# Casting six gate and up chunks and one block of x ahead of the first feed-forward phase

### Which function is being tuned?

```python
def attn(x, w_qkv, w_out, alpha, beta):      # x: (16, 2048, 1024) f32
    q, k, v = split(x @ w_qkv)                # 16 heads of 64
    q, k = elu(q) + 1, elu(k) + 1
    outs = []
    for d in (clip(sigmoid(alpha), 1e-8), clip(sigmoid(beta), 1e-8)):   # decay per head
        kv = scan(k * v, d)                   # out[t] = d * out[t-1] + in[t]
        ks = scan(k, d)
        outs.append(q * kv / clip(sum(q * ks, heads' columns), 1e-6))
    return concat(outs) @ w_out               # 2048 -> 1024

def ffn(x, w_gate, w_up, w_down):             # int32 weights in -127..127, scale 1/127
    return (silu(x @ (w_gate / 127).T) * (x @ (w_up / 127).T)) @ (w_down / 127).T   # 1024 -> 3072 -> 1024

x = layernorm(x + attn(x))
x = layernorm(x + ffn(x))
```

### What was edited?

Chunks 3, 4 and 5 of gate and up in the first pass get places of their own: four in ring slots 0 to 7, whose `w` weights of the first pass have been used, and two (up 4 and up 5) in the part of `hbuf` that held the k and q projections of the second pass. Their casts, in the order g3, u4, u3, g4, g5, u5, are issued after those of the first pass's `w`, and behind them the cast of the third block of x. Chunks 6, 7, 8 then go into the three slots as chunks 0, 1, 2 leave them; chunks 9 to 11 follow as before. The ring's 14 loads for the second pass are issued together, at `g13`; before, 8 were issued at `g3` and 6 at `g13`. VectorE waits for the store of up 4 before `h12` and of up 5 before `h20`. The stores are spread anew.

```diff
+def early(M):
+    return 3 <= M < 6
+def gu_before(M):
+    return M - 6 if 6 <= M < 9 else M - 3
...
+    def gu_home(kind, M):
+        if not early(M):
+            buf = wg_buf if kind == "g" else wu_buf
+            return buf[:, M % 3 * 2048:M % 3 * 2048 + 2048]
+        if kind == "u" and M > 3:
+            o = 6144 + (0 if M == 4 else 4096)
+            return hbuf[:, o:o + 2048]
+        o = (0, 4096, 6144)[M - 3] if kind == "g" else 2048
+        return ring[:, o:o + 2048]
...
# SyncE: load_ring
+            if W_STEPS <= n < W_STEPS + NR0:
+                kind2, M = (("g", 3), ("u", 3), ("g", 4), ("g", 5))[
+                    (n - W_STEPS) // 2]
+                s.wait_ge(p_g if kind2 == "g" else p_u, 2 * M + 2)
+                gu_kept(s, kind2, M)
...
# SyncE: after each second unit of the g phase
-                if sg or m:
-                    store_gu("g", sg * NCK + m + 2)
-                    store_gu("u", sg * NCK + m + 2)
-                if sg == 0 and m == 1:
-                    for n in range(W_STEPS, W_STEPS + NR0):
-                        load_ring(n)
+                if sg == 0 and m == 0:
+                    store_gu("u", 4)
+                    store_gu("g", 3)
+                    store_gu("u", 3)
+                elif sg == 0 and m == 1:
+                    store_gu("g", 4)
+                    store_gu("g", 5)
+                    store_gu("u", 5)
+                elif sg == 0 and (m < 5 or 8 <= m < 11):
+                    store_gu("g", m + (4 if m < 5 else 1))
+                    store_gu("u", m + (4 if m < 5 else 1))
                 if sg == 0 and m == 6:
-                    for n in range(W_STEPS + NR0, W_STEPS + NR):
+                    for n in range(W_STEPS, W_STEPS + NR):
                         load_ring(n)
...
# GpSimd: cast_gu
-                g.wait_ge(used, 2 * (M - 2))
-                if gu_stored(kind, M - 3):
-                    gu_kept(g, kind, (M - 3) % NCK)
+                g.wait_ge(used, 2 * (gu_before(M) + 1))
+                if gu_stored(kind, gu_before(M)):
+                    gu_kept(g, kind, gu_before(M) % NCK)
...
+        def cast_early(kind, M):
+            if kind == "u" and M == 4:
+                g.wait_ge(a_k, NPR + 2)
+            elif kind == "u" and M == 5:
+                g.wait_ge(a_q, NPR + 2)
+            else:
+                n = NJ + (2 if kind == "u" else (0, 4, 6)[M - 3])
+                g.wait_ge(p_ring, n + 2)
+                ring_stored(g, n)
+                ring_stored(g, n + 1)
+            g.dma_start(out=gu_home(kind, M),
+                        in_=(wg_in if kind == "g" else wu_in)[M]).then_inc(
+                            c_wq[early_no(kind, M)], 16)
...
# GpSimd: the order of the casts
             if kind == "w":
                 for j in range(6 if sg == 0 and a == 0 else 0, NJ):
                     cast_ring(ring_next(w_step(sg, a, j)))
+                if sg == 0:
+                    for early_kind, M in (("g", 3), ("u", 4), ("u", 3),
+                                          ("g", 4), ("g", 5), ("u", 5)):
+                        cast_early(early_kind, M)
+                    cast_x(2)
...
             elif kind == "g" and a % 2 == 1:
-                M = sg * NCK + a // 2 + 3
-                cast_gu("g", M)
-                cast_gu("u", M)
-                if sg == 0 and a == 5:
-                    cast_x(2)
+                m = a // 2
+                M = sg * NCK + m + (6 if sg == 0 and m < 3 else 3)
+                if sg or not 3 <= m < 6:
+                    cast_gu("g", M)
+                    cast_gu("u", M)
...
# VectorE: h
+                if sg == 0 and a == 12:
+                    gu_kept(v, "u", 4)
+                elif sg == 0 and a == 20:
+                    gu_kept(v, "u", 5)
```

More of the change, by code:

```diff
@@ L219, in live, with early_no @@
     return idx - min(max(idx - NPR, 0), NHELD)
+def early(M):
+    return 3 <= M < 6
+def early_no(kind, M):
+    return M - 3 + (3 if kind == "u" else 0)
+def gu_before(M):
+    return M - 6 if 6 <= M < 9 else M - 3
 def gu_loads(kind, M):
-    return 16 * sum(gu_cast(kind, k) == gu_cast(kind, M)
+    return 16 * sum(gu_cast(kind, k) == gu_cast(kind, M) and not early(k)
                     for k in range(M % 3, M + 1, 3))
 def gu_stores(kind, M):
-    return 16 * sum(gu_stored(kind, k) for k in range(M % 3, M + 1, 3))
+    return 16 * sum(gu_stored(kind, k) and not early(k)
+                    for k in range(M % 3, M + 1, 3))
 def ring_stores(n):
@@ L453, in gu_landed @@
     def gu_landed(eng, kind, M):
+        if early(M):
+            eng.wait_ge(c_wq[early_no(kind, M)], 32)
+            return
         if kind == "g":
@@ L476, in gu_kept @@
         M = (g_last(m) if kind == "g" else u_last(m)) * NCK + m
+        if early(M):
+            eng.wait_ge(st_wq[early_no(kind, M)], 32)
+            return
         eng.wait_ge((st_wg if kind == "g" else st_wu)[m % 3],
@@ L580, in store_gu @@
                 return
-            slot = M % 3
-            buf, dst, st = ((wg_buf, wg_s, st_wg) if kind == "g"
-                            else (wu_buf, wu_s, st_wu))
+            st = (st_wg if kind == "g" else st_wu)[M % 3]
+            if early(M):
+                st = st_wq[early_no(kind, M)]
             gu_landed(s, kind, M)
-            s.dma_start(out=dst[M % NCK],
-                        in_=buf[:, slot * 2048:(slot + 1) * 2048]).then_inc(
-                            st[slot], 16)
+            s.dma_start(out=(wg_s if kind == "g" else wu_s)[M % NCK],
+                        in_=gu_home(kind, M)).then_inc(st, 16)
         def load_ring(n):
@@ L793, in transposes, with unit @@
             m.then_inc(done, 1)
-        def unit(wbuf, U, ps):
-            woff = (U // 2 % 3) * 2048 + U % 2 * 1024
+        def unit(kind, U, ps):
+            wbuf = gu_home(kind, U // 2)
+            woff = U % 2 * 1024
             for ki in range(NJ):
@@ L943, in _ @@
                 gu_landed(t, "g", M)
-                unit(wg_buf, U, C_ps).then_inc(p_g, 1)
+                unit("g", U, C_ps).then_inc(p_g, 1)
                 if a >= 2:
@@ L949, in _ @@
                 gu_landed(t, "u", M)
-                unit(wu_buf, U, D_ps).then_inc(p_u, 1)
+                unit("u", U, D_ps).then_inc(p_u, 1)
             elif kind == "f":
```

### Where does the old version spend its time?

One profiled execution on the slowest core, in us unless ns is written; L12 is line 12 of the kernel. 1 busy time (PEld: TensorE's weight loads), 2 busy tenths in 40 slices (PEclk: granted clock), 3 DMA queues, 4 the chain that ended last, 5 costly groups with the idle time before them and its releaser, 6 DMA issues.

```text
span 1687.6 us, 23221 instructions; the slowest of 8 cores (1675.7 to 1687.6 us)
## 1 busy us (share of the span) xinstructions
PE 1624.3 (96%) x7394; PEld 727.7 (43%) x7394; DVE 914.5 (54%) x1166; ACT 698.4 (41%) x812; POOL 81.1 (5%) x148
## 2 busy tenths in 40 slices
PE   5899988999999999999999999999999999999998
PEld 3334333344444444444444444444444444444443
DVE  5967753447645576455654476454764466622212
ACT  3434644116642356235541265522653345511312
POOL 3010100201000010001000010000100000000000
PEclk9878899999999999999999999999999999999999
DMA  9994899998568685565765665655865646353931
GB/s 188 207 209 96 161 221 244 225 221 244 173 176 185 187 222 168 163 175 153 203 175 162 175 179 176 188 160 158 224 174 154 176 141 188 120 158 83 279 129 50
DMA packets 161448, 298.35 MB, mean 177 GB/s; under 512 B 67123, under 2 KB 67124, under 8 KB 161332
## 3 DMA queue, kind: packets, MB, share of 16 engines
q1 hardware_dynamic: 140596, 242.34, 48.3%
q0 software_dynamic: 20736, 54.54, 19.2%
HBM read 276.89 MB, written 46.14 MB: 191 GB/s over the span
## 4 chain that ended last, share of the span: by engine, by line
PE 83%; DMA 8%; ACT 5%; SPq 2%; issue 1%; POOL 0%; DVE 0%; ACTq 0%; DVEq 0%; POOLq 0%
PE C_ps L798 17%; PE D_ps L798 16%; PE A_ps L781 11%; PE D_ps L924 8%; PE C_ps L924 8%; PE D_ps L901 5%; PE C_ps L901 5%; PE B_ps L781 5%; DMA ring<-wq 2%; DMA wu_s<-wu_buf 2%; DMA wu_buf<-wu 2%; SPq L538 2%; ACT junk L1042 1%; PE B_ps L861 1%; DMA ring<-wo_s 1%
## 5 line engine op out<-in xcount | busy, mean ns | idle before, releaser
L798 PE MATMUL D_ps<-y1T,wu_buf 128*128 128x512 bf16 x1536 | 369.3, 384 | 10.2 <-DMA wu_buf<-wu 8.9
L798 PE MATMUL C_ps<-y1T,wg_buf 128*128 128x512 bf16 x1536 | 367.9, 383 | 10.6 <-ACT sgb L1079 8.6
L1215 DVE TENSOR_TENSOR hbuf<-D_ps,sgb 128x512 bf16<-128x512 f32 x192 | 130.9, 684 | 209.9 <-PE D_ps L798 115.5
L798 PEld LDWEIGHTS D_ps<-y1T,wu_buf 128*128 128x128 bf16 x1536 | 151.4, 99 | 197.4 <-issue 28.8
L1079 ACT ACTIVATE sgb<-C_ps,cv_sb 128x512 bf16<-128x512 f32 x192 | 129.1, 687 | 258.7 <-PE C_ps L798 251.7
L798 PEld LDWEIGHTS C_ps<-y1T,wg_buf 128*128 128x128 bf16 x1536 | 150.4, 98 | 198.7 <-issue 32.1
L1042 ACT ACTIVATE junk<-work,stat 128x1024 bf16<-128x1024 f32 x60 | 68.8, 1148 | 344.1 <-DVE stat L1200 216.5
L924 PE MATMUL D_ps<-ring,hbuf 128*128 128x512 bf16 x624 | 185.6, 379 | 0.0
L924 PE MATMUL C_ps<-ring,hbuf 128*128 128x512 bf16 x624 | 185.6, 379 | 0.0
L781 PE MATMUL A_ps<-xT,wq_buf 128*128 128x512 bf16 x800 | 181.6, 380 | 2.5 <-DMA xT<-xy 2.0
L901 PE MATMUL C_ps<-ring,concat 128*128 128x512 bf16 x480 | 147.5, 390 | 3.8 <-DMA ring<-wo_s 3.8
(11 more groups left out here) (171 smaller groups left out, 1377.6 us busy)
## 6 DMA issues: line engine op xcount, KB each, us to landing
wg_buf<-wg_s SPq DMA_DIRECT2D x84, 512.0 KB, 4.3
wu_buf<-wu_s SPq DMA_DIRECT2D x84, 512.0 KB, 4.9
ring<-wd_s SPq DMA_DIRECT2D x150, 256.0 KB, 2.7
wq_buf<-wq_s SPq DMA_DIRECT2D x72, 512.0 KB, 3.8
ring<-wo_s SPq DMA_DIRECT2D x112, 256.0 KB, 3.1
out<-work POOLq DMA_DIRECT2D x28, 512.0 KB, 8.7
xy<-x POOLq DMA_DIRECT2D x32, 256.0 KB, 17.1
ring<-wd POOLq DMA_DIRECT2D x32, 256.0 KB, 13.3
```

What stands on the lines that cost most here:

```text
L798: m = t.matmul(ps[:, U % 2 * 512:U % 2 * 512 + 512], wbuf[:, woff + ki * 128:woff + (ki + 1) * 128], y1T[:, ki * ST:(ki + 1) * ST], start= ...
L1215: v.tensor_tensor(hbuf[:, a * ST:(a + 1) * ST], D_ps[:, U % 2 * 512:U % 2 * 512 + 512], sgb[U % 4][:], OP.mult).then_inc(v_h, 1)
```

### How long did it take before?

| | |
|---|---|
| measured, median of 3 | 1681.03 us (1679.87 to 1685.17) |
| the profiled execution's own time | 1689.13 us |
| its span on the slowest core (core 7) | 1687.6 us |
| spans of cores 0 to 3 / 4 to 7 | 1675.7 to 1681.6 / 1684.5 to 1687.6 us |
| mean granted clock, cores 0 to 3 / 4 to 7 | 0.989 to 0.991 / 0.975 to 0.979 |
| TensorE (PE) busy | 1624.3 us, 96% |
| VectorE (DVE) / ScalarE (ACT) busy | 914.5 us, 54% / 698.4 us, 41% |
| cast and output queue (software) | 54.54 MB, 19.2% of 16 engines |
| load and store queue (hardware) | 242.34 MB, 48.3% of 16 engines |

### What happened to the run time?

Change in run time: -0.48%.

The changed kernel took 1673.38 us (median of 6, 1669.9 to 1715.86). The ratio to the kernel before is 0.9952, 95% interval 0.9933 to 0.9971: 0.0048 x 1681.03, about 8.1 us faster.

A forecast was written before the change was run, and what follows sets the result against it. It took the stretch after 200 us as bound by casts of gate and up weights, with idle DMA capacity ahead; about 9.5 us of weight waits plus perhaps 1.5 of ring waits made 11 us: 1670 us, 8 in 10 between 1663 and 1680.

The forecast's parts named there:

- The capacity fits and no work is added: Ahead of the first g, the 4.2 MB moved need about 19 us of all DMA engines; about 33 us stand idle in 140:200.
- the estimated 19: Estimated us of all DMA engines for the 4.2 MB of casts moved ahead of the first g, at 221 GB/s.
- its 125 to 154 us: When the prediction expected the slots for the early casts to come free.
- After 200 us the casts of the gate and up weights are the limit: First-pass feed-forward: TensorE idles 7.3 us of 200:230 and 6.8 us of 260:300 while the DMA engines are full.
- Waits before 240 us go, a part of the late ones stays; 9.5 of 10.9 us for chunks: Chunks 3 to 8 lie ready early; 9 to 11 stay just in time; of 8.9 + 2.0 us waits about 9.5 goes.
- The ring term, 1.5 us: Of TensorE's 3.8 us of waits for the ring, perhaps 1.5 us goes.
- taking a removed wait as time gained: The sum counted about 9.5 us of weight waits and perhaps 1.5 us of ring waits as 11 us of time.
- The strongest way to the other side: Clock stays 0.81 another 60 us after 168:230, costing about 11 us; with late ring loads 1687 us; slower by over 0.3%: 0.08.

### Why was the prediction right in direction, and 3 us too large?

**The main cause of the 8 us is DMA time brought forward, out of a stretch where the DMA engines were full (168 to 300 us) into one where they were idle (140 to 168 us, share 0.10 before, 0.99 after).** That was the prediction's claim. It forecast 1670 us in a range of 1663 to 1680, 11 us faster; measured were 1673.38 us and about 8.1 us faster. The kernels line up by how much they bring forward, not by which wait they remove. "Mean core" is the mean span of the eight cores; "over 0.985" is that of the cores alone whose mean granted clock was over 0.985. DMA waits are those of TensorE for chunks, the transposed x and the second pass's ring loads, 60 to 420 us, over such cores of one execution. "Cast early" is what was cast ahead of the g phase on top of what the kernel before casts there:

| kernel | cast early | DMA waits | mean core | over 0.985 | ratio |
|---|---|---|---|---|---|
| before, run again | 0 | 11.9 us | 1673.0 us | 1672.6 us | 1.0002 |
| only the 8 ring loads deferred, `g3` to `g13` | 0 | 10.3 us | 1672.5 us | 1671.9 us | 0.9990 |
| all six places, but casts issued when the g phase has begun | 0 | 8.5 us | 1671.0 us | 1671.0 us | 0.9976 |
| only the x cast ahead | 1.05 MB | 4.8 us | 1669.0 us | 1667.0 us | 0.9983 |
| x cast ahead and ring loads deferred | 1.05 MB | 3.4 us | 1668.4 us | 1667.2 us | 0.9966 |
| six chunks ahead, x cast where it was | 3.1 MB | 0.5 us | 1664.7 us | 1663.8 us | 0.9963 |
| the whole change | 4.2 MB | 1.5 us | 1666.4 us | 1665.6 us | 0.9952 |

The ratios of neighbours overlap in their intervals (each is about 0.002 to either side); the order is read from the ends and from the waits. The whole change was measured at another time than the rest, against its own executions of the kernel before.

- *The capacity fits and no work is added*: right, with less room than the prediction read. It took 33 us of idle engines from a core whose clock was at 0.81; in the kernel before, run again, the share was 0.18 in 140:168 and 0.93 in 168:200 in the mean of the cores, which leaves about 25 us for the estimated 19. The places also came free later than its 125 to 154 us: the six casts went out between 139.6 and 158.4 us, and x had landed at 181 us (means of the cores). The sharpest proof is the pair with the same places: the six casts early gave a mean core of 1664.7 to 1666.4 us, issued late 1671.0 us. Of the 7 to 8 us of a core, some 1 to 2 are the places, the rest is the earlier time.
- *After 200 us the casts of the gate and up weights are the limit*: too narrow. The limit was all that the full engines carry. The row behind "a cast takes 13.0 us and up to 29.5" mixes 9 casts with 12 stores and loads of the same slots; the casts alone took 8.5 to 26.0 us, 13.2 in the median, and the 29.5 is a store.
- *The price of the capacity*: with the x cast alone moved, 1.05 MB at the 222 GB/s that the engines moved in 168:200 of the kernel with only the chunks ahead is about 4.7 us (an estimate), and the mean core gained 4.2 us. The chunks' 3.1 MB would be about 14 us, but there were only 11.9 us of DMA waits to remove, so a part of what was brought forward buys nothing: with the x cast left where it was, the time was the same within the measurement.
- *Waits before 240 us go, a part of the late ones stays; 9.5 of 10.9 us for chunks*: too careful. All of them went on all eight cores. Casting chunks 9 to 11 just in time cost TensorE no wait once the backlog in front of them was gone.
- *The ring term, 1.5 us*: mis-sized. Waits for second-pass ring loads were 2.0 us in the mean of the cores before (0.8 us when run again) and 1.5 us after. In its place the wait for the transposed x, which the prediction's sum left out, went from 1.9 us (0.8 us when run again) to 0.
- *The step that failed: taking a removed wait as time gained.* Against the kernel before run again, the DMA waits fell by 10.4 us (11.9 to 1.5), but TensorE's idle time between 60 and 420 us only by 5.2 us in the mean of the cores (32.9 to 27.7 us), because other waits stood behind them. Waits for ScalarE's logarithm of the denominators rose from 6.0 to 9.0 us: a new 2.9 us wait ahead of the last v projection, in nearly every kernel whose chunk waits were gone. Waits for the first pass's last output-projection weights were 7.6 us against 5.8; 6.8 of the 7.6 lie ahead of the first early cast, so at most 0.9 us of them can come from the early traffic, and the rest differs between executions for a reason that stays open. The time lost to a granted clock under full speed in 60:420 fell too, from 9.8 to 7.7 us. Together that is the 7.3 us by which the mean span of the cores differs between these two executions; over all executions the mean core gained 6.6 us, and the slowest core, which the ratio measures, 8.1.
- *The strongest way to the other side, a low clock that lasts because TensorE no longer stalls, at 1687 us*: without ground. The granted clock in 168:200 and 200:230 was 1.00 and 0.94 on the slowest core of the changed kernel; and the kernel before, run again, had no core under a mean of 0.989. The 0.81 belonged to that one execution, not to the kernel. Its trace spoke against the stall as well: the granted clock was 0.81 in 115.0:218.9 and 1.00 in 218.9:230.5, and that core's first wait for a chunk began only at 222.05 us. Of the 1687 us some 6, for late ring loads, had no row behind them.
- *A rival that nearly passed*: that the eight ring loads at `g3`, queued ahead of the stores on which the casts' slots depend, were the cause. Deferring them alone took chunk waits from 10.3 to 0.9 us, and the time stayed within its interval of the kernel before, because a wait of 7.7 to 10.1 us came up at the transposes of x: VectorE ended the last unit of this g phase 10.1 us earlier than in the kernel before run again (266.3 against 276.4 us, mean of the cores over 0.985), but the first unit of the next g phase only 0.8 us earlier (375.7 against 376.5). With the whole change these were 7.8 and 7.4 us. So which consumer runs dry depended on the order in the queues, and how long on how much the full stretch had to carry.

SyncE's loads went out more slowly beside GpSimd's casts: with the ring loads deferred alone, the fourteen took 25.73 us to issue on core 2, while casts issued at 222 to 248 us and the stores kept the DMA engines full (share 1.03), and in the changed kernel 9.90 us, behind a stretch in which the engines stood still (0.00 in 220:227). The Trainium skill (Trainium Kernel Development and Optimization, Key Constraints) says that DMAs of all issuing queues run on the same 16 engines and interleave; these traces agree, with 25.73 against 9.90 us.

The changed kernel leaves room unused: in 215:227 its DMA share is 0.14 in the mean of the cores (0.00 on core 1), and they are full again in 230:300 (1.02 in 230:260, 1.06 in 260:300 on core 2). On core 2 GpSimd's next cast goes out only at 229.12 us, after a wait of 39.51 us for TensorE. Whether moving ring loads into this gap would pay, no run shows.

### What carries over to other kernels?

Where DMA engines are full over a long stretch, look for the idle stretch ahead of it and count the bytes that can cross the border; deferring loads inside the full stretch only moved the wait to the next consumer here. Judge such a change by the sum of all waits on DMA up to the end of the stretch, not by the row that it aims at: that row went from 10.3 to 0.9 us here in a kernel whose time did not change measurably. And read what each engine would have to wait for next before a removed wait is counted as time: here 3 us of ScalarE stood right behind it.

### What did the runs show of the hardware?

A stall of TensorE can cost more than its length. In the kernel before, run again (core 2; start us, us, then the idle time before it), the unit after a wait of 5.72 us took 3.57 us, where its neighbours take 1.89:

```profile
260.90 1.89 PE L798 MATMUL C_ps<-y1T,wg_buf 128*128 128x512 bf16 x8 [0.68 <-DMA wg_buf<-wg]
268.51 3.57 PE L798 MATMUL D_ps<-y1T,wu_buf 128*128 128x512 bf16 x8 [5.72 <-DMA wu_buf<-wu]
271.87 1.93 PE L798 MATMUL C_ps<-y1T,wg_buf 128*128 128x512 bf16 x8
```

The granted clock of the stretches says the same, 0.83 over 260:280 in that kernel and 1.00 in the changed one (core 2 of each, the kernel before first):

```profile
260.00:280.00 20.00, 13.54 (x55) 5.67 (x55) 2.08 (x3) 1.98 (x3) 0.00 (x0) 0.83 1.07 270
```

```profile
260.00:280.00 20.00, 20.00 (x94) 9.07 (x93) 5.37 (x7) 5.28 (x6) 0.53 (x1) 1.00 1.11 269
```

At full clock (2.4 GHz) eight matmuls take 1.89 us here. In 268.51:271.87 the granted clock was 0.50, the lower of its two levels (1.2 GHz), and they took 3.57 us, so this wait cost about 1.7 us more than its 5.72; one of 0.68 us cost nothing more. The Trainium skill (TensorE: Matmul & The Clock Gate, Part 1) has the clock held back by default and released by activity; the trace agrees with 3.57 against 1.89 us.

The length of a wait does not tell alone whether the clock falls. On core 2 of the changed kernel a wait of 3.09 us for VectorE was followed by eight matmuls at full clock, and the new wait of 2.86 us for ScalarE by sixteen that took 5.21 us, where sixteen take 3.62 at full clock:

```profile
202.04 1.89 PE L860 MATMUL D_ps<-y1T,hbuf 128*128 128x512 bf16 x8 [3.09 <-DVE hbuf L1281]
221.47 5.21 PE L842 MATMUL B_ps<-xT,wq_buf 128*128 128x512 bf16 x16 [2.86 <-ACT denc L1090]
```
